# Normalised rows scattered into expert slots, expert tiles loaded as blocks

### Which function is being tuned?

```python
x = x + attention(layernorm(x), ctx_1024, mask)          # 16 heads
xt = layernorm(x)                                        # 3200 x 512
gates = softmax(xt @ gate_w)                             # 8 experts
topk_g, topk_i = top_k(gates, 2)
tok_w = topk_g.sum(-1)
h = gelu(einsum('nd,edh->enh', xt, w1) + b1[:, None])    # 256 hidden
y = einsum('enh,ehd->end', h, w2) + b2[:, None]
out = x + einsum('end,ne,n->nd', y, sel, tok_w)          # sel: the two experts of a token
```

### Which lines change?

GpSimd scatters whole normalised rows to the slots: each row of `sent_dram` has 514 numbers, the 512 values, twice the token's number, and the token's first slot. ScalarE computes those rows a second time, since the scatter comes some tiles after the slots are known; the normalised rows are no longer stored in token order. An expert tile is then one contiguous block of `sent_dram`, and SyncE loads it with a plain DMA. VectorE works out the destinations of a tile by comparing the slot number in each row with the row's own slot. Unused rows behind each expert's last slot are filled with zeros and a number out of bounds. The tile lists are computed on all 128 partitions instead of one. The slot lists, their loads and their transposes are gone.

```diff
+W = D + 2
-    norm_dram = nc.dram_tensor("norm_dram", [N + P, D], f32, kind="Internal").ap()
-    slots_dram = nc.dram_tensor("slots_dram", [SLOTS, 1], i32, kind="Internal").ap()
+    sent_dram = nc.dram_tensor("sent_dram", [SLOTS + P, W], f32, kind="Internal").ap()
...
 # SyncE
-                def store(t):
-                    if t < NT:
-                        sp.wait_ge(s_hn, t + 1)
-                        sp.sem_inc(s_held, 1)
-                        sp.dma_start(norm_tiles[t], hn[:, t % NH, :]).then_inc(s_hs[t % NH], 16)
...
+                def load(tile):
+                    if tile < MT:
+                        j = tile % U
+                        col = sp.value_load(tile_col[0:1, bass.ds(tile, 1)], min_val=0, max_val=E * RT)
+                        if tile >= U:
+                            sp.wait_ge(s_tt, tile - U + 1)
+                            sp.wait_ge(s_id4, tile - U + 1)
+                            sp.sem_inc(s_held, 1)
+                        sp.dma_start(t_in[:, j, :], sent_tiles[col]).then_inc(s_ti[j], 16)
+
+                sp.wait_ge(s_tl, 1)
+                for j in range(NH):
+                    sp.wait_ge(s_sc[j], 32 * scattered_before(NA, j))
+                for tile in range(U + 1):
+                    load(tile)
+                for tile in range(MT):
+                    if tile + 4 == MTA:
+                        sp.wait_ge(s_tl, 2)
+                        for j in range(NH):
+                            sp.wait_ge(s_sc[j], 32 * scattered_before(NT, j))
+                        sp.wait_ge(s_zs, 16 * E)
+                    load(tile + 4)
...
 # GpSimd
+                def scatter_row(t, c):
+                    r, k = t // G, t % G
+                    if c == 0:
+                        if t % G == 0:
+                            slots_of(r)
+                        pool.wait_ge(s_ag, t + 1)
+                        pool.sem_inc(s_held, 1)
                     pool.indirect_dma_start(
-                        out=slots_dram, out_offset=bass.IndirectOffsetOnAxis(ap=slots[:, 2 * r + c, k:k + 1], axis=0),
-                        in_=values[:, 2 * r + c, k:k + 1], in_offset=None,
-                        bounds_check=SLOTS - 1, oob_is_err=False).then_inc(done, 16)
+                        out=sent_dram, out_offset=bass.IndirectOffsetOnAxis(ap=slots[:, 2 * r + c, k:k + 1], axis=0),
+                        in_=again[:, t % NH, :], in_offset=None,
+                        bounds_check=SLOTS - 1, oob_is_err=False).then_inc(s_sc[t % NH], 16)
...
+                for t in range(8, NT):
+                    flat_residual(t + 3)
+                    scatter_row(t - 8, 0)
+                    scatter_row(t - 8, 1)
...
+                rows_after = {0: 17, 1: 18, 2: 19, 7: 20, 8: 21, 9: 22, 10: 23, 11: 24}
+                for tile in range(MT):
+                    j = tile % U
                     pool.wait_ge(s_yo, tile + 2)
                     pool.sem_inc(s_held, 1)
                     pool.indirect_dma_start(
-                        out=moe_dram, out_offset=bass.IndirectOffsetOnAxis(ap=idx_dst[:, j:j + 1], axis=0),
+                        out=moe_dram, out_offset=bass.IndirectOffsetOnAxis(ap=idx_dst[:, tile:tile + 1], axis=0),
                         in_=y_out[:, j, :], in_offset=None,
                         bounds_check=DUMMY - 1, oob_is_err=False).then_inc(s_ys[j], 16)
+                    if tile in rows_after:
+                        scatter_row(rows_after[tile], 0)
+                        scatter_row(rows_after[tile], 1)
...
+                    if 12 <= tile < 16:
+                        clear_rows(2 * (tile - 12))
+                        clear_rows(2 * (tile - 12) + 1)
...
 # TensorE
-                transpose_ids(0, E * RA, 0)
...
-                step(17, 0, 5)
-                transpose_ids(1, P, E * RT - P)
-                for tile in range(18, MTA):
+                for tile in range(17, MTA):
...
 # ScalarE, once for each row tile, eight tiles behind (rows 17 to 24 during expert tiles)
+                def normalised_again(t):
+                    if t >= 0:
+                        j = t % NH
+                        act.wait_ge(s_sh, t + 1)
+                        act.wait_ge(s_sl, t // G + 2)
+                        if t >= NH:
+                            act.wait_ge(s_sc[j], 32 * (t // NH))
+                        act.activation(again[:, j, 0:D], x1_all[:, t, :], ACT.Identity, bias=shift3[:, t:t + 1],
+                                       scale=rstd3[:, t:t + 1])
+                        act.activation(again[:, j, D:W], info[:, t, :], ACT.Copy).then_inc(s_ag, 1)
...
 # VectorE
-                def bias(tile):
+                def bias(tile, j, m):
+                    dve.wait_ge(s_ti[j], 16 * m + 16)
+                    dve.scalar_tensor_tensor(out=idx_dst[:, bass.ds(tile, 1)], in0=t_in[:, j, D + 1:D + 2],
+                                             scalar=my_slot[:, bass.ds(tile, 1)], in1=t_in[:, j, D:D + 1],
+                                             op0=ALU.not_equal, op1=ALU.add).then_inc(s_id4, 1)
```

More of the change, by code:

```diff
@@ L104, in cross_attention_and_routed_ffn @@
         attn_tiles = attn_dram.rearrange("(t p) d -> t p d", p=P)
-        ctx_sb = sb("ctx_sb", [P, 3, D])
+        ctx_sb = sb("ctx_sb", [P, 3, W])
         keys_in = ctx_sb[:, 0, 0:DC * KW].rearrange("p (c k) -> p c k", c=DC)
         vals_in = ctx_sb[:, 1, 0:DC * KW].rearrange("p (c k) -> p c k", c=DC)
-        bv_sb = ctx_sb[:, 2, :]
+        bv_sb = ctx_sb[:, 2, 0:D]
         mask_in = sb("mask_in", [TQ, KW], u8)
@@ L141, in cross_attention_and_routed_ffn @@
             onehot = sb1("onehot", [B, KT, LIST])
-            zrow = sb1("zrow", [P, D])
-            dummy_ids = sb1("dummy_ids", [P, SLOTS // P], i32)
+            zrow = sb1("zrow", [P, W])
             s_x = [sem("x_loaded_0"), sem("x_loaded_1")]
@@ L217, in _ @@
                           allow_small_or_imprecise_dtypes=True)
[L219 to L222, removed]
+                pool.memset(zrow[:, 0:D], 0.0)
+                then(pool.memset(zrow[:, D:W], float(DUMMY)))
+                pool.dma_start(sent_dram[SLOTS:SLOTS + P, :], zrow[:, :]).then_inc(s_od, 16)
                 pool.wait_ge(s_least, 5)
@@ L795, in cross_attention_and_routed_ffn @@
         tok_w = sb("tok_w", [P, NT])
[L796 to L799, removed]
+        tile_col = sb("tile_col", [P, MT], i32)
+        tile_exp = sb("tile_exp", [P, MT], i32)
         x_res = sb("x_res", [P, NB, D])
@@ L814, in cross_attention_and_routed_ffn @@
         o_last = w2_sb[:, :, :].rearrange("p e (h d) -> p (e h) d", d=D)
+        again = sb("again", [P, NH, W])
+        info = sb("info", [P, NT, 2])
+        zeros = x_res[:, :, :].rearrange("p j d -> p (j d)")[:, 2 * D:2 * D + W]
         stats3 = sb("stats3", [P, 6])
@@ L818, in cross_attention_and_routed_ffn @@
         std3 = sb("std3", [P, 1])
-        rstd3 = sb("rstd3", [P, 1])
+        rstd3 = sb("rstd3", [P, NT])
+        shift3 = sb("shift3", [P, NT])
         warm3 = sb("warm3", [1, 2])
@@ L843, in cross_attention_and_routed_ffn @@
         slots = sb("slots", [P, NG * 2, G], i32)
-        values = sb("values", [P, NG * 2, G], i32)
+        end_row = sb("end_row", [P, E])
+        beyond = sb("beyond", [P, E])
+        zero_rows = sb("zero_rows", [P, E], i32)
+        iota_p = sb("iota_p", [P, 1])
+        my_slot = sb("my_slot", [P, MT])
+        idx_dst = sb("idx_dst", [P, MT], i32)
         iota_e = sb("iota_e", [P, G, E])
@@ L847, in cross_attention_and_routed_ffn @@
         carry = sb("carry", [P, E, G])
[L848 to L867, removed]
+        iota_k = sb("iota_k", [P, E, RT])
+        iota_j = sb("iota_j", [P, MT])
+        iota_c = sb("iota_c", [P, E])
+        tiles_e = sb("tiles_e", [P, E])
+        sizes = sb("sizes", [P, SEG])
+        ends = sb("ends", [P, SEG])
+        firsts = sb("firsts", [P, SEG + 1])
+        jumps = sb("jumps", [P, SEG])
+        steps_e = sb("steps_e", [P, SEG])
+        one_e = sb("one_e", [P, SEG])
+        passed = sb("passed", [P, MTB, SEG])
+        product = sb("product", [P, MTB, SEG])
+        full = product[:, :, :].rearrange("p a b -> p (a b)")[:, 0:E * RT].rearrange("p (e k) -> p e k", e=E)
+        exp_f = sb("exp_f", [P, MTB])
+        start_f = sb("start_f", [P, MTB])
+        col_f = sb("col_f", [P, MTB])
         s_xr = [sem(f"residual_loaded_{j}") for j in range(NB)]
-        s_hs = [sem(f"normalised_stored_{j}") for j in range(NH)]
         s_xb = sem("residual_with_bias")
@@ L893, in cross_attention_and_routed_ffn @@
         s_tl = sem("tile_lists_ready")
[L894 to L900, removed]
+        s_sh = sem("shifts_ready")
+        s_ag = sem("normalised_again")
+        s_sc = [sem(f"rows_scattered_{j}") for j in range(NH)]
+        s_z = sem("zeros_ready")
+        s_zi = sem("zero_row_numbers_ready")
+        s_zs = sem("zero_rows_scattered")
         s_warm4 = sem("warm_ready_4")
```

(190 more changed lines are left out.)

10 lines of the change are left out of this document (2 added, 8 removed).

### Where does the old version spend its time?

The page is one execution under the profiler, slowest core; times in us unless marked ns, Lnnn a source line. Parts: engine busy times, 40 slices in busy tenths (PEclk is TensorE's granted clock), DMA queues, the critical chain, the costliest instruction groups (busy, mean ns, idle before and its releaser), DMA issues. The chain is left out here.

```text
span 1069.7 us, 25524 instructions
## 1 busy us (share of the span) xinstructions
PE 973.8 (91%) x6909; PEld 670.7 (63%) x6910; DVE 685.0 (64%) x1490; ACT 445.3 (42%) x1811; POOL 304.4 (28%) x486
## 2 busy tenths in 40 slices
PE   4899989999999999999999859999778789999990
PEld 2566577777777777777777525666555457676660
DVE  3582138888888888888888724766724434334665
ACT  1233136666666666666666612222222222222210
POOL 1001001111111111111111022366547765555650
PEclk9999889999999999999999869999889999999995
DMA  9521024444122122122122226778135553335878
GB/s 219 163 62 31 19 80 140 134 145 136 53 63 62 55 60 63 53 63 61 53 63 63 65 76 189 223 165 141 42 79 92 98 118 121 127 127 182 283 262 304
DMA packets 57210, 121.35 MB, mean 113 GB/s; under 512 B 13706, under 2 KB 24851, under 8 KB 56562
## 3 DMA queue, kind: packets, MB, share of 16 engines
q1 hardware_dynamic: 42098, 82.98, 27.4%
q0 software_dynamic: 14352, 36.61, 12.4%
q10 hardware_dynamic: 720, 1.31, 0.3%
HBM read 86.27 MB, written 36.43 MB: 115 GB/s over the span
## 5 line engine op out<-in xcount | busy, mean ns | idle before, releaser
L670 ACT ACTIVATE a_all<-s_all,m_neg 100x121 f32 (+1 forms) x624 | 237.4, 383 | 71.9 <-DVE m_neg L718 71.9
L547 PE MATMUL ps<-ctx_sb,shared 128*128 128x121 f32 x1248 | 169.5, 281 | 2.1 <-issue 2.1
L547 PEld LDWEIGHTS ps<-ctx_sb,shared 128*128 128x128 f32 x1248 | 154.4, 195 | 3.4 <-issue 3.3
L555 PE MATMUL ps<-shared,ctx_sb 128*121 128x512 f32 x312 | 146.7, 614 | 0.0
L707 DVE COPY aT<-ps 121x400 f32<-121x400 f32 x156 | 88.7, 569 | 49.3 <-PE ps L582 49.0
L1360 ACT ACTIVATE oT<-ps 128x512 f32<-128x512 f32 x57 | 34.1, 597 | 203.4 <-PE ps L1245 203.4
L670 ACT ACTIVATION_READ_ACCUMULATOR a_all<-s_all,m_neg (+1 forms) x624 | 116.9, 187 | 0.0
L1255 PE MATMUL ps<-w_sb,oT 128*128 x456 | 111.0, 387 | 0.8 <-ACT oT L1360 0.8
L1270 PE MATMUL ps<-w_sb,hT 128*128 x228 | 109.5, 604 | 1.5 <-DVE hT L1598 1.5
L582 PE MATMUL ps<-ident,a_all 100*121 100x100 f32 x624 | 100.6, 284 | 2.9 <-ACT a_all L670 2.4
L701 DVE TENSOR_TENSOR s_all<-ps,mask_add 100x484 f32 (+1 forms) x156 | 101.3, 651 | 0.3 <-PE ps L571 0.3
(11 more groups left out here) (231 smaller groups left out, 1357.4 us busy)
## 6 DMA issues: line engine op xcount, KB each, us to landing
ctx_sb<-ctx_tiles SPq DMA_DIRECT2D x78, 242.0 KB, 2.5
a_in<-moe_dram SPq DMA_DIRECT2D x17, 512.0 KB, 5.1
w_sb<-w SPq DMA_DIRECT2D x16, 512.0 KB, 4.2
attn_dram<-o_norm POOLq DMA_DIRECT2D x39, 200.0 KB, 2.6
x_in<-x SPq DMA_DIRECT2D x8, 800.0 KB
a_in<-attn_dram SPq DMA_DIRECT2D x25, 256.0 KB, 4.7
x_res<-x SPq DMA_DIRECT2D x25, 256.0 KB, 3.7
norm_dram<-hn SPq DMA_DIRECT2D x25, 256.0 KB, 4.8
```

Of the source, the lines that this page charges most:

```text
L547: last = pe.matmul(ps[:, KPS, c * KW:(c + 1) * KW], wk_sb[:, k, c * P:(c + 1) * P], keys_in[:, k, :], start=(k == 0), stop=(k == DC - 1))
L555: last = pe.matmul(ps[0:KW, VPS, :], vals_in[:, k, :], wv_sb[:, k, :], start=(k == 0), stop=(k == DC - 1))
L670: last = act.activation(a_all[:, k, :], s_all[:, i % 2, k, :], ACT.Exp, bias=m_neg[:, k:k + 1], accum_out=l_tile[:, i % 2, k:k + 1])
```

### How long did it take before?

| what | value |
|---|---|
| median of 3 runs (lowest to highest) | 1076.43 us (1075.8 to 1078.66) |
| the profiled execution's own time | 1071.25 us |
| its span | 1069.7 us |
| PE busy in the span | 973.8 us (91%) |
| VectorE (DVE) busy | 685.0 us (64%) |
| ScalarE (ACT) busy | 445.3 us (42%) |
| GpSimd (POOL) busy | 304.4 us (28%) |
| bytes moved by DMA | 121.35 MB, mean 113 GB/s |

### Did it help?

Faster: a run takes 2.4% less time than it did.

The kernel after takes 1052.05 us (median of 4 runs, 1049.06 to 1052.82) against 1077.1 us before (median of 4 runs, 1075.8 to 1078.66). The ratio is 0.976, 95% interval 0.974 to 0.979. The two traced spans, 1069.7 and 1050.0 us, differ by 19.7 us.

The account below looks back on a forecast made before the run. The prediction took GpSimd to set the pace in the first 18 expert tiles and TensorE later. About 20 us there plus 1 to 2 at the start, summed as 21, gave 1076 - 21 = 1055 us, range 1046 to 1067.

Parts of the forecast that it names:

- The term of the first 18 tiles: Expert tiles 0 to 17, paced by GpSimd: 97.7 us should fall to 74 plus some 4, a gain of about 20 us.
- slow first matmuls: Start of the expert tiles: some 4 us on top of 18 times 4.1 us (3.78 us against 1.73).
- The term of the start: End of the row-tile stage: last of the first 15 row tiles must land before the first load; 1 to 2 us gain.
- ScalarE's second normalising: Rows computed again on ScalarE: claimed to lie off the path.
- The term of the last 39 tiles: Last 39 expert tiles and the end: stay as they are, with the gathers' bytes moved to SyncE's queue.
- The strongest way to end slower: Row tiles, 700 to 740 us: whole-row scatters at 153 GB/s lose 26 us, about 1081 us; called unlikely, slower 0.09.
- the four-byte scatters cause much of the busy share: DMA engines, 700 to 740 us, busy 0.86: a guess, given as why the slower outcome is unlikely.
- The sum: Whole kernel: 1076 - 21 = 1055 us.

### Why was the prediction right, and which terms were mis-sized?

**Main cause.** Before, GpSimd issued a gather, an output scatter and one or two slot scatters for each of the first 18 expert tiles, about 1.0 us of its time each, with index copies and gaps: 4.7 to 6.6 us a round against TensorE's 4.1. The change took the gathers and copies off it, and those 18 tiles fell from 97.74 to 79.94 us, 17.8 of the 19.7 us between the traced spans. TensorE's idle time there fell from 16.6 to 3.2 us; most of the rest is that its matmuls ran at a mean granted clock of 0.98 instead of 0.94. From 792 to 874 us the old kernel's chain of waits runs on GpSimd alone.

Three runs bear it out. With the slot scatters alone left out of the old kernel the 18 tiles took 82.6 us, and TensorE waited for no gather in them, though every gather and index copy was still there; so the gathers' latency is not the cause. With GpSimd kept busy by memsets in the new kernel, 2.9 us a tile where the removed work had taken some 2.1, the traced span went from 1050.0 back to 1069.7 us with no DMA added, though by another way, a row buffer that ScalarE had to wait for. With one gather a tile added to the new kernel, whose rows nobody uses, the 18 tiles took 84.0 us.

One part of the 17.8 us is not the pace of the rounds: ahead of the 19th tile the old kernel waited for its second slot list, 7.4 us from one up-projection to the next where the new kernel takes 4.1. With the slot scatters left out that step still took 6.6 us, so some 2.5 of these 3.3 us belong to the wait for the list and not to the slot scatters.

The Trainium skill, page "DMA: Bandwidth & Descriptors", section "SWDGE vs HWDGE vs iDMA", says that GpSimd computes the descriptors of the DMAs that it issues in software, while those of SyncE and ScalarE are made by hardware. The trace agrees, as far as two different kinds of DMA can show it: an indirect one keeps GpSimd busy for 1.0 us, and SyncE's plain load of a tile is a 0.33 us issue.

**The term of the first 18 tiles.** The prediction said 18 times 4.1 us plus some 4 for slow first matmuls, 78 us, a gain of about 20. It measured 79.94, a gain of 17.8. Tile 0 to tile 1 costs 5.5 us, 1.4 more than the pace, so the slow first matmuls cost 1.4 us and not 4. Another 4.7 us over the pace lie in later tiles, for which the prediction had no term: that the stretch came within 2 us is partly luck, two misses of opposite sign. By VectorE's bias additions, the periods that end at tiles 7, 8, 11, 12 and 14 are 0.3 to 0.9 us over the pace, where VectorE does routing and tile-list work between its steps for TensorE, and that of tile 17 is 0.9 us over, behind a table load of ScalarE (1.28 us on the chain of waits). GpSimd's slower pace covered such work before. That VectorE's work costs this is read from where the long periods lie; no run took it away.

**The term of the start** came out smaller. The prediction gave it 1 to 2 us for the shorter way to the first block, with ScalarE's second normalising off the path; the traces measured 0.3. The way was right: the scatter of the last of the first 15 row tiles has to land before SyncE may load (issued by 772.1 us, first load at 775.2). But that row tile was itself late: its second normalising stands on ScalarE behind the last row tile's deviation, which began at 767.8 us instead of 766.3, since a short scan of tile counts on VectorE had taken 1.88 us instead of 0.16. So that normalising did lie on the path here. The old kernel's other two traces give the term more: counted from the third row tile's transposes, tile 0 began after 140.4, 141.6 and 142.0 us in the old kernel's three traces and after 140.1, 140.2 and 140.5 in the three with the change. In the two longer ones a normalising step of VectorE took 2.05 and 2.30 us (0.78 in the first). This is read from the traces and was not tried by a run.

**The term of the last 39 tiles**, given as zero, measured 1.6 us: the old kernel's TensorE waited once for a gather there, 1.2 us for one that took 6.92 us to land while the DMA engines, loading the finished outputs, were busy 0.88 of the time (985 to 1005 us). The new one, loading by SyncE's queue, kept TensorE fully busy from tile 18 to tile 56 (155.92 us busy of 155.92).

**The strongest way to end slower**, row scatters held to 153 GB/s by busy DMA engines, did not happen: from 700 to 740 us they moved 207 GB/s at a busy share of 0.65, against 153 GB/s at 0.86 before, and TensorE stayed at 40.00 of 40.00 us. That the four-byte scatters cause much of the busy share, as the prediction guessed, fits two numbers: the median scatter of slot numbers took 4.5 us to land, that of whole rows 3.4; and in the first 18 expert tiles, with the 20 slot scatters left out of the old kernel, the DMA engines were busy 0.34 of the time at 111 GB/s instead of 0.51 at 94.

**The sum** was 21 us; the traces give 19.7 and the timed medians 25. That 19.7 comes so near is luck in part too: the first 18 tiles and the start fell short by some 2 and 1 us, and the last 39 tiles gave 1.6 us that were put at nothing. The 5 us between lie in the spread of the old kernel: its executions ran from 1069.4 to 1078.7 us over all runs, its second and third traces had spans of 1071.7 and 1074.4 us, and what differs between these traces is above all one up-projection at 1.2 instead of 2.4 GHz (2.0 us) and the normalising step that ran long beside a GpSimd addition (1.3 to 1.5 us). Against the old kernel's medians of a later session, in which the new one was not timed, 1072.56 and 1075.04 us, the gain would be 20.5 to 23 us. What moves the clock in a given execution was not found.

### What carries over to other kernels?

Where GpSimd issues indirect DMAs in a loop, count its issues, copies and gaps per round and set that sum against the pace of the bottleneck engine in that stretch: a mean busy share of 28% hid a stretch in which it set the pace, busy 66% and with gaps between most instructions. Scattering data once to where it will be read turned later gathers into plain loads that another engine could issue, and that paid here although more bytes moved (130 MB instead of 121). When an engine is relieved, look for what its slowness covered: here small VectorE work between tiles, and a buffer that ScalarE may not rewrite.

### What did the runs show of the hardware?

An indirect scatter of 128 rows keeps GpSimd busy equally long whether a row has 4 bytes (1,012 ns mean) or 2,056 bytes (1,011 ns).

The scan of 8 numbers took 0.16 us on one partition before. On 128 partitions it took 1.88, 1.88 and 1.86 us in the three traces with the change, while a scan of 40 numbers on 128 partitions took 0.24 us (after, at 764.91 us), so the partitions alone do not make it long. Each time it ended 0.04 to 0.05 us after an addition on GpSimd that had begun during it. In the kernel after (VectorE's timeline, then GpSimd's):

```profile
759.45 1.88 DVE L1470 TENSOR_TENSOR_SCAN ends<-one_e,sizes 128x8 f32<-128x8 f32 x1
```

```profile
760.00 1.29 POOL L1032 TENSOR_TENSOR x_res<-x_res,bo_sb 128x512 f32<-128x512 f32 x1
```

Before, GpSimd had no such addition in the scan's time. The Trainium skill, page "SBUF — State Buffer", section "SBUF: two separate sides", says that a VectorE operation with two SBUF inputs and a GpSimd operation that reads SBUF contend for a shared pair of ports: whichever starts first holds it for the whole instruction, and the other is blocked. The trace agrees in part: the scan ended as if it had waited for the addition (759.45 + 1.88 = 761.33 against 760.00 + 1.29 = 761.29 us), but by the records the scan started first, and the addition took the 1.29 us that it takes elsewhere. The old kernel has a like case in a normalising step of VectorE, 0.55 us at its shortest: 2.05 and 2.30 us in two traces, ending 0.30 us after a GpSimd addition that had begun 0.46 and 0.72 us after it. No run moved the two apart, so this is a coincidence seen five times and not a test.
